# A scan over four batches: the last batch in pieces of 768 and 256 tokens, with a program of its own for the short piece

## The chip, the core and the metric

One core of a Trainium2 chip runs the whole layer in one launch. Its engines run beside each other: TensorE (PE) multiplies, VectorE (DVE) and GpSimd (POOL) work elementwise, ScalarE (ACT) does activations and copies out of PSUM, and SyncE's queue (SP) issues most DMAs. They wait for each other on semaphores. The metric is the time of one execution in microseconds, lower is better.

## What is computed

`x` has 4 batches of 1024 tokens with 64 channels. Per batch a state-space block (128 inner channels `d`, 16 states `n`) runs over the tokens, then two layer norms and projections, a residual, and an expert layer of 8 experts in which each token goes to one expert:

```python
dA = jnp.exp(d_t[..., None] * A)
h = dA * h + (d_t * u_t)[..., None] * B_t[:, None, :]      # over the tokens, per state n
y = jnp.einsum('bdn,bn->bd', h, C_t)                      # then + u * D, * silu(z), out projection
...
t = x + block(layer_norm(x)); xn = layer_norm(t)
idx = argmax(softmax(xn @ gate_w + gate_b)); pos = rank of the token within its expert
hmid = relu(einsum('ecd,edf->ecf', buf, w1) + b1); ybuf = einsum('ecf,efd->ecd', hmid, w2) + b2
out = t + ybuf[idx, pos] * prb * (pos < capacity)
```

## The kernel before

The work is a list of units, `UNITS` (L33): batches 0 to 2 whole (8 tiles of 128 tokens), batch 3 as two halves of 4 tiles. Channels lie on the 128 partitions, tokens on the free axis. `CARRY` is the number of the last unit but one; its last column of each state is copied to `hl` by ScalarE (`carry`) and starts the scan of the unit behind it.

For unit v and state n, with k = 16v + n:
- SP brings the rows B and C of the state, broadcast to all partitions, into one of four slots each (`bring_B`, `bring_C`, L326 to L338; DRAM tensor `bc_rows`, tiles `bsb` and `csb`). A B row waits until the slot's last product is done (`s_mul`), a C row until POOL's (`s_pP`). Both stand in one queue, B two states ahead of C.
- ScalarE computes `dA` (`decay`, L582), in a ring of 3.
- VectorE multiplies `Cp` (delta times u, in PSUM) with the B row into `Bp` (L1068; in the half units two states at once, `drive_pair`, L1075, which waits for both rows) and scans (L1090) into `h`, a ring of 3.
- POOL multiplies `h` with the C row into `prod` (L433), a ring of 4, and TensorE adds it to `Yp` with the identity as weights (`add_state`, L829).

The output steps of unit v, `back(v, n)` on each engine, are interleaved with the 16 states of unit v + 1: gate (L1104, `yt`), output projection (L841, L846 into `M0`), norm, transposes (L856), projection (L861), residual (L1117), transposes (L870), centring (L878), gate logits (L885), then the routing on VectorE (L1126 to L1140), the token's rank within its expert (`back` n = 15 on TensorE, L891 to L899) and its slot (L1149 to L1166). POOL then scatters the unit's rows, tile by tile, to `slots_dram` (`scatter`, L472): unit v's scatters stand between the products of unit v + 2, the scatters of unit 3 (4 tiles) behind unit 4's last product (L490).

When all scatters have landed (`b_sent`, L363), SP loads each expert's rows (L365, tiles `xe`, laid over `h`, `csb` and `bsb`), TensorE transposes them (`turn`, L971), multiplies up (L982) and down (L992), VectorE finishes the expert in nine steps (L1243 to L1257) and POOL scatters five tiles per expert to the output (L501). An expert's 5 tiles are taken as two chunks, of 3 and 2 (`CHUNKS`).

The last unit is not scattered. It is computed densely: all eight experts for its 4 tiles, with a one-hot that silences the others, in 16 blocks of an up (`dense_up`, L1009, 512 columns) and a down (`dense_down`, L1021, 4 tiles), between the chunks. Its own output steps run behind its last sum (L1026), its rank at the third chunk (L1037).

On each engine the order is the program's; nothing is reordered. Wait and signal are always semaphores.

## Time and profile before

| | us |
|---|---|
| median of 3 runs | 418.41 (416.57 to 421.34) |
| the profiled execution's own time | 418.05 |
| its span, first to last instruction | 416.3 |
| busy: PE, DVE, ACT, POOL | 339.4, 316.8, 230.2, 268.3 |

A busy share is an average over stages: the state-space units run from about 39 to 319 us, the experts from about 332 us on. What ends the waits in each stage is in the rows further down.

### The profile page before, as it was taken

The numbers are of one execution on the slowest core, as the hardware profiler recorded it, in microseconds if no ns is written. First come the engines' busy times: TensorE is split into PE (matmuls) and PEld (weight loads), VectorE is DVE, ScalarE is ACT, GpSimd is POOL, SyncE is SP. The second block draws the span as 40 slices with busy tenths as digits, with TensorE's granted clock in tenths as the row PEclk, the third lists the DMA queues.
The fourth block names the chain that finished last, engine by engine and source line by source line (L and its number), as shares of the span: only waits on it lengthen the run. The fifth ranks groups of instructions, "written<-read, shape, count | busy, mean of one in ns | idle before, by whom it ended". The sixth has DMA issues, their size and how long they took to land. (4 is left out here: it accounts for less than half of the span.)

```text
span 416.3 us, 4344 instructions
## 1 busy us (share of the span) xinstructions
PE 339.4 (82%) x1293; PEld 192.4 (46%) x1293; DVE 316.8 (76%) x350; ACT 230.2 (55%) x397; POOL 268.3 (64%) x202
## 2 busy tenths in 40 slices
PE   7823979557988799897979997977876799999980
PEld 3312423124534345643535554534333668788860
DVE  4899987999997978999796889799875127345551
ACT  5456588608776944668694646555341246545420
POOL 2527837986664777789587689668956104666572
PEclk9965898999899856889985699988699579999995
DMA  5187999989777975789784348978970720000000
GB/s 103 26 311 256 233 274 414 346 250 400 279 275 247 277 227 175 237 260 300 241 277 164 95 150 228 271 221 224 217 225 10 211 51 6 6 21 13 12 5 13
DMA packets 44306, 78.60 MB, mean 189 GB/s; under 512 B 16419, under 2 KB 22339, under 8 KB 44282
## 3 DMA queue, kind: packets, MB, share of 16 engines
q1 hardware_dynamic: 41450, 73.88, 57.3%
q0 software_dynamic: 2832, 4.44, 3.9%
q8 instruction: 10, 0.16, 0.2%
q14 instruction: 14, 0.11, 0.1%
HBM read 72.30 MB, written 7.41 MB: 191 GB/s over the span
## 5 line engine op out<-in xcount | busy, mean ns | idle before, releaser
L433 POOL TENSOR_TENSOR prod<-h,csb 128x1024 f32<-128x1024 f32 (+1 forms) x80 | 153.2, 1921 | 61.7 <-DVE h L1090 34.2
L829 PE MATMUL Yp<-prod,ident 128*128 128x512 f32 x256 | 146.3, 697 | 19.5 <-POOL prod L433 19.0
L1090 DVE TENSOR_TENSOR_SCAN h<-dA,Bp 128x1024 f32<-128x1024 f32 (+1 forms) x64 | 128.8, 2017 | 4.0 <-DVE Bp L1075 0.6
L586 ACT ACTIVATE dA<-delta,aneg 128x1024 f32<-128x1024 f32 (+1 forms) x80 | 76.7, 972 | 35.8 <-DVE h L1090 31.5
L829 PEld LDWEIGHTS Yp<-prod,ident 128*128 128x128 f32 x256 | 51.1, 219 | 84.1 <-issue 42.3
L1068 DVE TENSOR_TENSOR Bp<-Cp,bsb 128x1024 f32<-128x1024 f32 x48 | 59.1, 1232 | 5.1 <-DMA bsb<-bc_rows 3.5
L501 POOL DMA_INDIRECT out_dram<-dA,h x20 | 20.0, 1001 | 32.3 <-DVE dA L1257 27.4
L472 POOL DMA_INDIRECT slots<-rows_,slot x28 | 28.2, 1007 | 6.0 <-issue 4.9
L1075 DVE TENSOR_TENSOR Bp<-Cp,bsb 128x1024 f32<-128x1024 f32 x16 | 19.7, 1233 | 6.1 <-DMA bsb<-bc_rows 5.2
L1243 DVE TENSOR_TENSOR dA<-Bp,b2s 128x320 f32<-128x320 f32 x8 | 3.9, 492 | 26.1 <-PE Bp L992 26.1
L501 POOL DMA_INDIRECT out_dram<-dA,csb x15 | 15.3, 1022 | 10.3 <-DVE dA L1257 6.6
L982 PE MATMUL Cp<-prod,w1s 128*128 128x384 f32 (+1 forms) x64 | 21.4, 459 | 0.0
L1090 DVE TENSOR_TENSOR_SCAN h<-dA,hl,Bp 128x512 f32<-128x512 f32 x16 | 20.0, 1271 | 1.3 <-DVE Bp L1075 1.1
L992 PEld LDWEIGHTS Bp<-w2s,prod 128*128 128x128 f32 x160 | 19.0, 192 | 2.9 <-ACT prod L734 1.4
L992 PE MATMUL Bp<-w2s,prod 128*128 128x64 f32 x160 | 18.9, 273 | 0.0
L1021 PEld LDWEIGHTS M<-w2s,csb 128*128 128x128 f32 x128 | 16.3, 192 | 4.4 <-issue 4.3
L726 ACT ACTIVATE prod<-Bp 64x384 f32<-64x384 f32 (+1 forms) x16 | 6.8, 427 | 18.6 <-PE Bp L971 18.5
L743 ACT ACTIVATE csb<-Yp,b1c 128x512 f32<-128x512 f32 x16 | 11.0, 687 | 10.5 <-PE Yp L1009 10.5
L878 PEld LDWEIGHTS M<-cen,bT 64*128 64x128 f32 x64 | 11.5, 261 | 11.5 <-ACT bT L620 7.9
L1009 PE MATMUL Yp<-hxT,w1s 72*128 72x512 f32 x32 | 16.6, 599 | 0.0
L1021 PE MATMUL M<-w2s,csb 128*128 128x64 f32 x128 | 16.4, 271 | 0.0
L878 PE MATMUL M<-cen,bT 64*128 64x64 f32 x64 | 12.2, 351 | 5.1 <-ACT bT L620 5.1
(251 smaller groups left out, 533.2 us busy)
## 6 DMA issues: line engine op xcount, KB each, us to landing
bsb<-bc_rows SPq DMA_DIRECT2D x48, 512.0 KB, 5.4
csb<-bc_rows SPq DMA_DIRECT2D x48, 512.0 KB, 5.5
bsb<-bc_rows SPq DMA_DIRECT2D x32, 256.0 KB, 4.9
csb<-bc_rows SPq DMA_DIRECT2D x32, 256.0 KB, 4.3
slots<-fill POOLq DMA_DIRECT2D x1, 2600.0 KB, 23.2
...
```

What stands on the lines that cost most here:

```text
L433: po.tensor_tensor(prod[:, k % 4, c], h[:, k % 3, c], csb[:, k % CSLOTS, c], ALU.mult).then_inc(s_pP, 1)
L472: po.indirect_dma_start(slots_dram[:, :], bass.IndirectOffsetOnAxis(ap=slot[:, v % 2, t:t + 1], axis=0), rows(v)[:, t, :], None, bounds_ch ...
L501: po.indirect_dma_start(out_rows, bass.IndirectOffsetOnAxis(ap=xe[e][:, k, R_ID:R_ID + 1].bitcast(I32), axis=0), yo[:, e % 2, k, :], None, ...
L586: ac.activation(dA[:, k % 3, c], at(delta, UNITS[v][0])[:, c], ACT.Exp, scale=aneg[:, n:n + 1]).then_inc(s_dA, 1)
L829: ins = te_.matmul(Yp[:, HB[q]], idn, prod[:, k % 4, HB[q]], start=False, stop=(n == 15), skip_group_check=True)
L878: ins = te_.matmul(M1[:, t * C:(t + 1) * C], bT[0:C, (4 * q + t) * P:(4 * q + t + 1) * P], cen[:, :], start=True, stop=True)
L982: te_.matmul(Cp[:, k * HALF:k * HALF + (k1 - k0) * P], w1s[:, e, k * P:(k + 1) * P], xT[:, e % 2, k0 * P:k1 * P], start=True, stop=True).t ...
L992: ins = te_.matmul(Bp[:, HALF + k * C:HALF + (k + 1) * C], part[:, e % 2, k * P:(k + 1) * P], w2s[:, e, i, :], start=(i == 0), stop=(i == 1))
L1021: ins = te_.matmul(M0[:, t * C:(t + 1) * C], hid[:, j % 2, t * P:(t + 1) * P], w2s[:, e, part, :], start=False, stop=(j == BLOCKS - 1 and ...
L1068: ve.tensor_tensor(Bp[:, :], Cp[:, :], bsb[:, k % CSLOTS, :], ALU.mult).then_inc(s_mul, 1)
L1075: ve.tensor_tensor(Bp[:, :].rearrange("p (n l) -> p n l", n=2), Cp[:, c].unsqueeze(1).broadcast_to([P, 2, HALF]), bsb[:, k % CSLOTS:k % CS ...
L1090: ve.tensor_tensor_scan(h[:, k % 3, c], dA[:, k % 3, c], Bp[:, :] if whole else Bp[:, HB[n % 2]], hl[:, n:n + 1] if v == CARRY + 1 else 0. ...
```

## The change

`LT = 2`: the last unit is the last 2 tiles (256 tokens), the one before it 6 tiles (768). Only the last unit is dense, so the dense part's blocks have 256 columns and 2 tiles. `CARRY`'s half-filled quads are handled by `quad`, and its steps use `M0` as a second bank beside `M1`; the last unit's use `Cp` and `Yp`. The main loops end at unit 3; unit 4 is written out by hand:

- SP loads its B and C rows four states at a time into buffers that are free by then, between the rows of states 2 to 5 of unit 3.
- VectorE makes four states' products at once, POOL two states' with C, in place in `h`; TensorE adds them in pairs (`add_pair`).
- The output steps of unit 3 stand between unit 4's states where their data is expected.
- The expert rows are laid over `csb` and `bsb` alone; the memset of `xT` is behind the first product; `down(0)` is one chunk earlier.

```diff
-UNITS = [(b, 0, T) for b in range(B - 1)] + [(B - 1, 0, T // 2), (B - 1, T // 2, T // 2)]
+LT = 2
+LW = LT * P
+UNITS = [(b, 0, T) for b in range(B - 1)] + [(B - 1, 0, T - LT), (B - 1, T - LT, LT)]
...
+        rows_B = [four(x) for x in (trel[:, :], tabs[:, :], ex[:, :], delta[:, 0, :])]
+        rows_C = [four(x) for x in (te[:, :], u[:, 0, :], bcs[:, 0, :], bcs[:, 1, :])]
...
+        def ring(q):
+            return (N * LAST - 3 + q) % 3
...   (SP)
+            def bring_four(q):
+                b, c = UNITS[LAST][0], span(LAST)
+                for dst, sems, r in ((rows_B[q], qb_in, 4 * q), (rows_C[q], qc_in, N + 4 * q)):
+                    sp.dma_start(dst, bc_rows[b, r:r + 4, c].unsqueeze(0).broadcast_to([P, 4, LW])).then_inc(sems[q], 16)
...
+                    if v == CARRY and n == 2:
+                        sp.wait_ge(f_du, B)
+                        sp.wait_ge(s_dA, N * CARRY)
+                        sp.wait_ge(s_sum, N * (CARRY - 1) + 1)
+                    if v == CARRY and 2 <= n < 6:
+                        bring_four(n - 2)
...   (POOL)
+            def products(p):
+                k, w = N * LAST + 2 * p, slice(p % 2 * 2 * LW, (p % 2 + 1) * 2 * LW)
+                buf = h[:, ring(p // 2), w]
+                pool.wait_ge(qc_in[p // 2], 16)
+                pool.wait_ge(s_scan, k + 2)
+                po.tensor_tensor(buf, buf, rows_C[p // 2].rearrange("p n l -> p (n l)")[:, w], ALU.mult).then_inc(s_pP, 2)
+            back(CARRY, 13)
+            for p in range(N // 2):
+                scatter(CARRY - 1, p, p + 1)
+                products(p)
+                if p == 0:
+                    pool.wait_ge(s_sum, N * LAST)
+                    pool.wait_ge(s_pP, N * LAST + 2)
+                    po.memset(xT[C:P, :, :], 0.0).then_inc(e_zero, 1)
+                    pool.wait_ge(e_zero, 1)
+            back(LAST, 13)
+            scatter(CARRY, 0, UNITS[CARRY][2])
...   (ScalarE, behind unit 3)
+            for n in range(8):
+                decay_last(n)
+            carry(N - 1)
+            for n in range(8, 12):
+                decay_last(n)
+            back(CARRY, 2)
+            back(CARRY, 3)
+            for n in range(12, N):
+                decay_last(n)
+            for n in (5, 6, 8, 9, 10, 11, 13, 14, 15):
+                back(CARRY, n)
...   (TensorE, behind unit 3)
+            def add_pair(p):
+                k, c = N * LAST + 2 * p, span(LAST)
...
+                pe.wait_ge(s_pP, k + 2)
+                for i in range(2):
+                    ins = te_.matmul(Yp[:, c], idn, h[:, ring(p // 2), (p % 2 * 2 + i) * LW:(p % 2 * 2 + i + 1) * LW],
+                                     start=False, stop=(p == 7 and i == 1), skip_group_check=True)
+                ins.then_inc(s_sum, 2)
+            add_state(CARRY, 15)
+            back(CARRY, 1)
+            add_pair(0)
+            add_pair(1)
+            back(CARRY, 4)
+            back(CARRY, 5)
+            add_pair(2)
+            back(CARRY, 6)
...
+            add_pair(6)
+            add_pair(7)
+            back(CARRY, 15)
+            for n in (1, 4, 6, 8, 10, 12, 15):
+                back(LAST, n)
...   (VectorE)
+            def drive_four(q):
+                k, c = N * LAST + 4 * q, span(LAST)
+                dve.wait_ge(s_scan, k)
+                dve.wait_ge(qb_in[q], 16)
+                ve.tensor_tensor(four(Bp[:, :]), Cp[:, c].unsqueeze(1).broadcast_to([P, 4, LW]), rows_B[q],
+                                 ALU.mult).then_inc(s_mul, 4)
+            def scan_last(n):
+                k, q, w = N * LAST + n, n // 4, slice(n % 4 * LW, (n % 4 + 1) * LW)
+                if n % 4 == 0:
+                    if q < 3:
+                        dve.wait_ge(s_pP, N * LAST - 2 + q)
+                    else:
+                        dve.wait_ge(s_sum, N * LAST + 4)
+                    dve.wait_ge(s_mul, k + 4)
+                dve.wait_ge(s_hl, max(n + 1, N - 2 + min(q, 2)))
+                dve.wait_ge(s_dA, k + 1)
+                ve.tensor_tensor_scan(h[:, ring(q), w], dA[:, ring(q), w], Bp[:, w], hl[:, n:n + 1], ALU.mult,
+                                      ALU.add).then_inc(s_scan, 1)
```

SP's queue where unit 3 begins, before: rows of 1024 for unit 2's last states, then unit 3's rows, each 512 wide.

```order
L330 DMA bsb<-bc_rows 128x1024
L337 DMA csb<-bc_rows 128x1024 x2
L330 DMA bsb<-bc_rows 128x512 x2
L337 DMA csb<-bc_rows 128x512
L330 DMA bsb<-bc_rows 128x512
L337 DMA csb<-bc_rows 128x512
L330 DMA bsb<-bc_rows 128x512
L337 DMA csb<-bc_rows 128x512
L330 DMA bsb<-bc_rows 128x512
```

And in the change, from the same place:

```order
L363 DMA bsb<-bc_rows 128x1024
L370 DMA csb<-bc_rows 128x1024 x2
L363 DMA bsb<-bc_rows 128x768 x2
L370 DMA csb<-bc_rows 128x768
L363 DMA bsb<-bc_rows 128x768
L370 DMA csb<-bc_rows 128x768
L363 DMA bsb<-bc_rows 128x768
L370 DMA csb<-bc_rows 128x768
L363 DMA bsb<-bc_rows 128x768
L381 DMA trel<-bc_rows 128x4x256
L381 DMA te<-bc_rows 128x4x256
L370 DMA csb<-bc_rows 128x768
```

Unit 3's rows are 768 wide, and from its third state on two loads of 4 x 256 for unit 4 stand behind each state's pair, for four states.

POOL through unit 4, before: scatters of unit 2 (`slots<-rows_,slot`) between the first products, then unit 3's four scatters and the memset behind the last product.

```order
L433 TENSOR_TENSOR prod<-h,csb 128x512
L472 DMA slots<-rows_,slot 5120x130
L433 TENSOR_TENSOR prod<-h,csb 128x512
L472 DMA slots<-rows_,slot 5120x130
L433 TENSOR_TENSOR prod<-h,csb 128x512 x6
L457 TENSOR_TENSOR earlier<-earlier,oh 128x64
L461 COPY rows_<-ids 128x4
L433 TENSOR_TENSOR prod<-h,csb 128x512 x3
L472 DMA slots<-rows_,slot 5120x130 x4
L492 MEMSET prod 64x1280
L457 TENSOR_TENSOR earlier<-earlier,oh 128x8x4
```

In the change, from the last product of unit 3 on:

```order
L478 TENSOR_TENSOR prod<-h,csb 128x768 x3
L502 TENSOR_TENSOR earlier<-earlier,oh 128x64
L506 COPY rows_<-ids 128x6
L517 DMA slots<-rows_,slot 5120x130
L541 TENSOR_TENSOR h<-h,te 128x512
L550 MEMSET prod 64x1280
L517 DMA slots<-rows_,slot 5120x130
L541 TENSOR_TENSOR h<-h,te 128x512
...
L517 DMA slots<-rows_,slot 5120x130
L541 TENSOR_TENSOR h<-h,bcs 128x512
L502 TENSOR_TENSOR earlier<-earlier,oh 128x8x6
L517 DMA slots<-rows_,slot 5120x130 x6
```

Every one of the eight products now stands behind a scatter; the memset is behind the first, and six scatters of unit 3 follow the last.

VectorE in the middle of unit 4, before (products of two states, scans of 512, the output steps of unit 3):

```order
L1075 TENSOR_TENSOR Bp<-Cp,bsb 128x1024
L1090 SCALAR_TENSOR_TENSOR h<-dA,hl,Bp 128x512
L1107 TENSOR_REDUCE bs<-sq 128x4
L1090 SCALAR_TENSOR_TENSOR h<-dA,hl,Bp 128x512
L1075 TENSOR_TENSOR Bp<-Cp,bsb 128x1024
L1090 SCALAR_TENSOR_TENSOR h<-dA,hl,Bp 128x512 x2
L1075 TENSOR_TENSOR Bp<-Cp,bsb 128x1024
L1090 SCALAR_TENSOR_TENSOR h<-dA,hl,Bp 128x512 x2
L1075 TENSOR_TENSOR Bp<-Cp,bsb 128x1024
```

And in the change:

```order
L1203 SCALAR_TENSOR_TENSOR h<-dA,hl,Bp 128x256 x2
L1190 TENSOR_TENSOR Bp<-Cp,tabs 128x1024
L1203 SCALAR_TENSOR_TENSOR h<-dA,hl,Bp 128x256
L1228 TENSOR_REDUCE bs<-sq 128x6
L1203 SCALAR_TENSOR_TENSOR h<-dA,hl,Bp 128x256
L1231 TENSOR_TENSOR n<-M,bs 128x6x64
L1203 SCALAR_TENSOR_TENSOR h<-dA,hl,Bp 128x256 x2
L1190 TENSOR_TENSOR Bp<-Cp,ex 128x1024
L1203 SCALAR_TENSOR_TENSOR h<-dA,hl,Bp 128x256 x2
L1238 TENSOR_TENSOR rows_<-M,xs_in 128x6x64
```

One product makes four states, the scans are 256 wide, and the norm step (`n<-M,bs`) of unit 3 has come to VectorE.

## Rows read from the trace of the kernel before

**Rows 1.** Busy us (instructions) of each engine by stretch; then PEclk, DMA share, GB/s.
```profile
240.00:279.00 39.00, 31.96 (x150) 17.50 (x148) 34.44 (x46) 22.16 (x64) 30.07 (x27) 0.97 0.80 227
332.00:339.00 7.00, 5.77 (x19) 3.40 (x20) 2.17 (x12) 3.43 (x9) 0.00 (x0) 0.59 0.48 117
339.00:390.00 51.00, 51.00 (x334) 41.21 (x335) 24.39 (x58) 26.89 (x52) 27.13 (x28) 1.00 0.04 11
```
**Rows 2.** Groups by shape, 60 to 240 us: busy us, mean ns, idle before.
```profile
L433 POOL TENSOR_TENSOR prod<-h,csb 128x1024 f32<-128x1024 f32 x42 | 98.7, 2353 | 41.7 <-DVE h L1090 24.1 <-issue 9.9 <-DMA csb<-bc_rows 7.1
...
L1090 DVE TENSOR_TENSOR_SCAN h<-dA,Bp 128x1024 f32<-128x1024 f32 x41 | 93.7, 2286 | 2.5
```
**Rows 3.** VectorE in unit 3: timeline (start, us), then groups, 240 to 279 us.
```profile
240.34 1.23 DVE L1075 TENSOR_TENSOR Bp<-Cp,bsb 128x1024 f32<-128x1024 f32 x1
...
279.00 1.23 DVE L1075 TENSOR_TENSOR Bp<-Cp,bsb 128x1024 f32<-128x1024 f32 x1
...
L1090 DVE TENSOR_TENSOR_SCAN h<-dA,Bp 128x512 f32<-128x512 f32 x16 | 19.1, 1212 | 1.0 <-DVE Bp L1075 0.6 <-ACT hl L591 0.2
L1075 DVE TENSOR_TENSOR Bp<-Cp,bsb 128x1024 f32<-128x1024 f32 x9 | 11.1, 1233 | 2.6 <-DMA bsb<-bc_rows 2.1
```
**Rows 4.** Timeline of POOL: two scatters of unit 3, then unit 4's end.
```profile
257.49 1.01 POOL L472 DMA_INDIRECT slots<-rows_,slot  x1 [0.17 <-issue]
...
259.96 1.01 POOL L472 DMA_INDIRECT slots<-rows_,slot  x1 [0.17 <-issue]
...
316.33 1.26 POOL L433 TENSOR_TENSOR prod<-h,csb 128x512 f32<-128x512 f32 x1 [0.54 <-issue]
318.17 1.01 POOL L472 DMA_INDIRECT slots<-rows_,slot  x1 [0.58 <-issue]
...
322.03 0.98 POOL L472 DMA_INDIRECT slots<-rows_,slot  x1 [0.30 <-issue]
323.05 1.16 POOL L492 MEMSET prod<- 64x1280 f32 x1
```
**Rows 5.** SP's first load of expert rows, and all loads to landing.
```profile
324.31 2.08 SPq L365 DMA_DIRECT2D h<-slots  x4
...
DMA to landing us min/median/max: 3.1/6.4/7.2
```
**Rows 6.** Timeline of VectorE: slots of unit 3, gate product of unit 4.
```profile
316.40 0.18 DVE L1155 TENSOR_TENSOR M<-M,oh 128x32 f32<-128x32 f32 x1
...
317.25 0.16 DVE L1166 TENSOR_TENSOR slot<-M,bs 128x4 int32<-128x4 f32 x1
...
318.81 0.69 DVE L1104 TENSOR_TENSOR yt<-Yp,sz 128x512 f32<-128x512 f32 x1 [1.39 <-PE Yp L829]
```
**Rows 7.** TensorE: first expert transpose (timeline), then rows of the critical chain.
```profile
331.90 0.85 PE L971 MATMUL Bp<-ident,h 128*64 128x128 f32 x3
...
382.53 0.89 PE M L1021 x8
...
384.62 0.86 PE Yp L1009 x2
...
388.69 2.19 PE Bp L992 x20
```
**Rows 8.** Timeline of POOL: its ten last scatters to the output.
```profile
395.95 0.97 POOL L501 DMA_INDIRECT out_dram<-dA,csb  x1 [2.42 <-DVE dA L1257]
397.22 1.29 POOL L501 DMA_INDIRECT out_dram<-dA,csb  x1 [0.30 <-issue]
...
408.03 0.97 POOL L501 DMA_INDIRECT out_dram<-dA,bsb  x1 [0.30 <-issue]
```
**Rows 9.** DMA totals of full stretches: 68 to 78, 326 to 331, 82 to 86 us.
```profile
DMA packets 1167, 4.19 MB, mean 419 GB/s; under 512 B 143, under 2 KB 143, under 8 KB 1167
...
DMA packets 2840, 1.44 MB, mean 289 GB/s; under 512 B 65, under 2 KB 2840, under 8 KB 2840
...
DMA packets 1995, 0.66 MB, mean 166 GB/s; under 512 B 1802, under 2 KB 1991, under 8 KB 1995
```

More of the change, by code:

```diff
@@ L643, in back @@
                                   bias=float(E * CAP)).then_inc(b_base, 1)
+                if n == (15 if v == CARRY else 13) and not last(v):
+                    act.drain()
+                    if v >= 2:
+                        act.wait_ge(b_sent, sent(v - 1))
+                    for t in range(nt):
+                        ins = ac.activation(rows(v)[:, t, 0:C], cg[:, t, :], ACT.Copy, scale=bs[:, 12, t:t + 1])
+                    ins.then_inc(b_h3, 1)
             act_set()
```

277 lines of the change are left out of this document (157 added, 120 removed).

## The prediction

> **What bounds the kernel now.** I read the busy time by stretch first. Before the experts the work is a sequence of units (a batch, or half of the last one). In unit 3 (240 to 279 us) VectorE is busy for 34.4 of 39 us and POOL for 30.1 [rows 1]; unit 4 (279 to 317 us) looks alike. The reader should see that no engine is full, but that VectorE is near it, with POOL close behind. From 339 to 390 us TensorE is busy for 51.0 of 51.0 us at a granted clock of 1.00: the expert part is TensorE's. Between them, 317 to 332 us, is one dependent chain: unit 4's output rows are finished step by step, while POOL scatters unit 3's rows and SP loads the experts' rows back.
>
> Then the chain of waits and the end. TensorE starts on the experts at 331.90 (I call this M). Its work on the seventh expert ends at 388.69 + 2.19 = 390.88, VectorE finishes that expert, and POOL starts its ten last scatters at 395.95, about 1.28 apart, the last one ending at 409.00 [rows 7, 8]. The span ends at 416.3. So the end is M, plus 59.0 of TensorE, plus 25.4 of tail.
>
> **The change part by part.**
>
> *Unit 3, 512 to 768 wide.* The scan takes 2.29 at 1024 and 1.21 at 512, so 1.75 at 768 [rows 2, 3]. VectorE's product into PSUM takes 1.23 at 1024 [rows 3]; the gate product, which has one operand and no result in PSUM, takes 0.69 at 512 [rows 6], so I take 0.95 at 768. Before, unit 3 took from 240.34 to 279.00, 38.7 us: 8 paired products (9.8), 16 scans (19.1), and 9.8 of unit 2's output steps, gaps and waits, of which 2.1 were waits for bsb rows [rows 3]. After: 16 x 0.95 + 16 x 1.75 + 9.8 + 8 more gaps of 0.1 = 53.8, less the 2.1, since single rows are let out one slot at a time instead of in pairs: 51.7. Unit 4 starts at 292.0. POOL does not hold it: its product takes 1.27 at 512 and 2.35 at 1024, so 1.8, and with a scatter (1.01 + 0.2) 3.0 a state for the first eight, against VectorE's 2.8 plus the output steps [rows 2, 4].
>
> *The preloads.* Eight DMAs of 512 KB in 1 KB packets go out between the rows of states 2 to 5 of unit 3, on SP's queue. What is queued behind them are the rows of states 3 onwards, for which VectorE (bsb) and POOL (csb) wait. No row of before has 1 KB packets. The stretches where the queue is full bound them: 4 KB packets at 419 GB/s, 520-byte ones at 289 GB/s, 256-byte ones at 166 GB/s [rows 9]. A linear cost per packet between the first two gives 47 ns on each of 16 engines, 350 GB/s, so 3.0 us for each step of two DMAs; a state's own two rows (786 KB) take 1.9. A state lasts about 3.2 us with its share of output steps, so the backlog grows by 4 x (3.0 + 1.9 - 3.2) = 6.8 us. A bsb row may go out once its slot's last reader is done, three states (9.6 us) ahead; with some 3.5 for an unhurried landing that leaves 6. I take no stall; at 289 GB/s it is 3 us, at 166 GB/s 14 us.
>
> *Unit 4, 512 to 256 wide.* VectorE: 4 products of 1.23, 16 scans of about 0.67 (the same line through 2.29 and 1.21), and nine output steps of unit 3, about 18 to 20 us. POOL is longer: eight products of 128x512 (1.27 each) alternate with unit 2's eight scatters; before, product and scatter together have a pitch of 2.47 [rows 4]. The first product needs two scans: 292.0 + 1.3 + 1.4 = 294.7, ends at 296.0; the memset that was in the tail is now here (1.16, 1.3 with its wait [rows 4]): 297.3; seven more pairs, 17.3: the last product ends at 314.6. Before it ended at 316.33 + 1.26 = 317.59. So halving unit 4 is bought mostly for nothing: POOL's scatters set its length.
>
> *From the last product to M.* Six tiles of unit 3 (before four) must be scattered before the first expert's rows can be loaded, and their slots are now computed behind unit 4's sum. Sum of the last pair 0.9 (at half the clock), rank matmuls 0.6, slots 1.0 (316.40 to 317.41 [rows 6]), 0.8 until the first scatter starts (318.17 [rows 4]), five pitches of 1.29, landing 2.3 after the last one's start (322.03, and SP goes on at 324.31 [rows 4, 5]), and the first load, 3.1 at least [rows 5]. 314.6 + 0.9 + 0.6 + 1.0 + 0.8 + 6.4 + 2.3 + 3.1 = 329.7 for M, against 331.90. Unit 4's own chain took 13.1 from the gate product (318.81) to M with four tiles; with two I estimate 11 including its rank matmuls, now ahead of the experts: 315.6 + 11 = 326.6, hidden by 3 us. The gain is 2.2.
>
> *The dense part, four tiles to two.* Per block TensorE does an up (0.86) and a down (0.89) [rows 7]; columns and tiles halve, so 0.43 and 0.44. Ahead of the seventh expert's down stand 11 ups and 9 downs: 4.7 + 4.0; the bias rows, the transposes, unit 4's rank and the second transpose, which waited for ScalarE, give about 1.3 more (estimate). 10.0 in all, uncovered, since TensorE was full. POOL then is close: eight experts of five scatters at 1.28 are 52 us from about M + 14, so M + 66, while the forecast has POOL end at M + 49 + 5.1 + 13.1 = M + 67. One more microsecond off TensorE would give nothing. The tail of 25.4 stays.
>
> *Sum:* 2.2 + 10.0 = 12.2, against the profiled execution: a span of 404.1, and 418.05 - 12.2 = 405.9 for its time, which lies 0.4 under the median of the runs. I predict **406**.
>
> *A rule on the clock.* TensorE had a granted clock of 0.59 from 332 to 339 us, behind a stretch in which it stood idle between short steps; then 1.00 [rows 1]. The Trainium skill, TensorE: Matmul & The Clock Gate, section "Part 1: The HAM clock gate (the "warmup" mystery)", says that an idle array drops to half its clock until it has been kept busy. By that rule unit 4, whose sums are now half as wide, is colder than before. What it would do here is the second rival.
>
> **The rivals.**
>
> 1. *The preloads delay unit 3's rows.* For it: the rows now in flight are wider, and VectorE already waited 2.1 us on bsb in this stretch [rows 3]. Against: 520-byte packets moved at 289 GB/s. From 3 to 14 us of stall: 409 to 420. Chance 0.18, about evenly on either side of 1%.
> 2. *The hand-written order of unit 4 stalls.* VectorE's residual step (between scans 9 and 10) waits for TensorE's six projections, which stand behind the sum of POOL's third pair. I have it ready about when VectorE comes; POOL's slack behind VectorE is 3 us. At half the clock each of TensorE's steps there doubles, some 5 us over the chain; less the slack, and with unit 4's own chain past the loads, 2 to 5 us: 408 to 411. Chance 0.14.
> 3. *POOL becomes the bound of the experts.* If its scatters take 1.4 instead of 1.28 once eight experts follow without a break, 40 of them cost 5 us: 409 to 411. For it: some took 1.26 to 1.29 instead of 0.97. Chance 0.12.
> 4. *Slower than before.* The DMA engines take per packet and not per byte: a 1 KB packet costs what a 4 KB one does (156 ns), each preload step takes 10 us, and the stall is 4 x (10 + 1.9 - 3.2) - 6 = 29: 435. It decides against the change from 105 ns a packet (155 GB/s) on. Against: 256-byte packets reached 166 GB/s, 25 ns each. Chance 0.06.
>
> **How the numbers follow.** Forecast 0.50, at 403.5 to 408; its spread is the unmeasured sizes (768, 256) and the first load, about a microsecond each. The range reaches over rivals 2 and 3 and the lower part of 1: 403.5 to 413. More than 1% (what a measurement here can tell) faster is below 414.2: 0.50 + 0.14 + 0.12 + 0.08 = 0.84. Within 1%: the rest of rival 1, 0.10. Slower: 0.06.
>
> **What would show it.** Unit 4's first product at 292 (later, with waits for bsb rows behind the preloads: rival 1). POOL with hardly a gap between unit 4's first and last product, which ends near 315 (gaps that end on VectorE's scans: rival 2). The first expert transpose near 330, released by the load and not by TensorE's chain. Ups and downs of 0.43, and 6.6 us from one expert's down to the next. POOL's last scatter 67 behind M (a POOL without gaps from the second expert on: rival 3). The prediction is wrong if unit 3 takes more than 54 us, or if less than 8 us come out of the expert part.

## The result, and the profile after

The changed kernel takes 416.92 us (median of 42 runs, 410.70 to 422.26), the kernel before 421.34 (42 runs, 416.07 to 426.56). The ratio is 0.9905, with a 95% interval of 0.9875 to 0.9934: about 1% faster. Executions of one kernel spread over some 3%, so medians here are of all of them, and ratios and intervals of those within 1.5% of its fastest; e2's profile is of a slower one. The forecast was 406 (403.5 to 413), 3% faster. The profiled execution has a span of 411.5 us against 416.3, so 4.8 us less where 12.2 were forecast.

The stretches of the kernel after, in the columns of [rows 1]. Unit 3 begins at 233.3 us here, unit 4 at 295.8, the experts (M) at 336.85.

```profile
240.00:292.00 52.00, 38.59 (x145) 24.43 (x144) 38.85 (x36) 22.04 (x57) 30.67 (x22) 0.78 0.78 256
315.00:330.00 15.00, 12.26 (x53) 9.27 (x51) 4.39 (x20) 3.89 (x15) 7.76 (x9) 0.50 0.04 12
330.00:340.00 10.00, 4.79 (x25) 3.55 (x26) 2.83 (x17) 2.15 (x8) 1.90 (x2) 0.50 0.59 161
340.00:385.00 45.00, 44.34 (x290) 37.54 (x289) 23.32 (x54) 25.53 (x56) 25.70 (x26) 0.99 0.14 36
```

Two things strike. In unit 3 VectorE is busy for 38.9 of 52 us, where it had 34.4 of 39: something holds it up. And from 315 to 340 us TensorE has half its clock (0.50), where the kernel before had 0.77 from 315 to 332 us and 0.59 from 332 to 339 [rows 1].

VectorE in unit 3, timeline and then groups (busy, mean ns, idle time before), the answer to [rows 3]:

```profile
233.26 0.97 DVE L1184 TENSOR_TENSOR Bp<-Cp,bsb 128x768 f32<-128x768 f32 x1
234.32 1.75 DVE L1214 TENSOR_TENSOR_SCAN h<-dA,Bp 128x768 f32<-128x768 f32 x1
...
261.15 0.97 DVE L1184 TENSOR_TENSOR Bp<-Cp,bsb 128x768 f32<-128x768 f32 x1 [4.35 <-DMA bsb<-bc_rows]
...
269.15 0.97 DVE L1184 TENSOR_TENSOR Bp<-Cp,bsb 128x768 f32<-128x768 f32 x1 [5.09 <-DMA bsb<-bc_rows]
...
295.80 1.23 DVE L1190 TENSOR_TENSOR Bp<-Cp,trel 128x1024 f32<-128x1024 f32 x1
...
L1214 DVE TENSOR_TENSOR_SCAN h<-dA,Bp 128x768 f32<-128x768 f32 x16 | 28.0, 1751 | 1.8 <-DVE Bp L1184 0.8 <-ACT hl L658 0.6 <-POOL prod L478 0.2
L1184 DVE TENSOR_TENSOR Bp<-Cp,bsb 128x768 f32<-128x768 f32 x16 | 15.5, 967 | 10.3 <-DMA bsb<-bc_rows 9.9
```

Scan and product have the forecast sizes (1.75 and 0.97), but VectorE waits 9.9 us for B rows. SP's own timeline shows what goes with it: behind the first preloads an issue takes up to 3.4 us, where it took 0.32 at 234 us.

```profile
239.12 1.48 SPq L370 DMA_DIRECT2D csb<-bc_rows  x1
...
244.29 3.05 SPq L370 DMA_DIRECT2D csb<-bc_rows  x1
...
252.37 3.37 SPq L370 DMA_DIRECT2D csb<-bc_rows  x1
```

From the last product to the experts, timelines of POOL, TensorE, VectorE and SP, the answers to [rows 4 to 7]:

```profile
314.97 1.27 POOL L541 TENSOR_TENSOR h<-h,bcs 128x512 f32<-128x512 f32 x1
...
317.44 1.27 POOL L541 TENSOR_TENSOR h<-h,bcs 128x512 f32<-128x512 f32 x1
...
324.81 1.00 POOL L517 DMA_INDIRECT slots<-rows_,slot  x1 [1.72 <-DVE slot L1287]
...
331.23 0.97 POOL L517 DMA_INDIRECT slots<-rows_,slot  x1 [0.30 <-issue]
...
315.79 2.73 PE L971 MATMUL M<-ggw,bT 64*128 64x8 f32 x12
318.44 3.78 PE L1119 MATMUL Yp<-h,ident 128*128 128x256 f32 x8
...
336.85 0.82 PE L1057 MATMUL Bp<-ident,csb 128*64 128x128 f32 x3 [1.97 <-DMA csb<-slots]
...
323.89 0.17 DVE L1287 TENSOR_TENSOR slot<-M,bs 128x6 int32<-128x6 f32 x1
...
333.49 4.19 SPq L410 DMA_DIRECT2D csb<-slots  x6
```

The slots are ready at 324.06, 5.4 us behind the last product. TensorE's gate products and the last two pairs, at half clock, stand in between. The experts, in the chain of work that ended last, answer to [rows 7]:

```profile
370.29 0.43 PE Yp L1095 x2
370.73 2.18 PE Bp L1078 x20
372.91 0.45 PE M L1107 x4
...
377.32 2.18 PE Bp L1078 x20
...
383.91 2.19 PE Bp L1078 x20
```

An up is 0.43, a down 0.45, one expert's down follows the other by 6.6 us, and the seventh ends at 386.10, M + 49.25 (before: M + 59.0). POOL's scatters to the output, the first of the first expert, the first of the second, and the last:

```profile
350.95 0.97 POOL L559 DMA_INDIRECT out_dram<-dA,csb  x1 [18.75 <-DVE dA L1401]
...
358.22 0.97 POOL L559 DMA_INDIRECT out_dram<-dA,csb  x1 [1.03 <-DVE dA L1401]
...
403.05 0.97 POOL L559 DMA_INDIRECT out_dram<-dA,bsb  x1 [0.30 <-issue]
```

From 358.22 on POOL has only the 0.30 us between two scatters: five scatters last 6.6 us, as long as an expert on TensorE. The last ten run from 390.21 to 404.02, and the span ends 7.5 behind.

### The profile page after: what moved, and what is told of

The parts are those of the page before. It is cut to its first block and busy times, and to the rows that moved or that the text cites. A ratio compares the mean times of both kernels' runs of the same rounds, so it can differ in the third digit from the quotient of the medians.

```text
span 411.5 us, 4213 instructions
## 1 busy us (share of the span) xinstructions
PE 315.6 (77%) x1257; PEld 187.5 (46%) x1257; DVE 318.1 (77%) x355; ACT 224.6 (55%) x398; POOL 271.0 (66%) x196
## 5 line engine op out<-in xcount | busy, mean ns | idle before, releaser
L478 POOL TENSOR_TENSOR prod<-h,csb 128x1024 f32<-128x1024 f32 (+1 forms) x64 | 141.9, 2220 | 64.9 <-DVE h L1214 29.0
L907 PE MATMUL Yp<-prod,ident 128*128 128x512 f32 (+1 forms) x256 | 131.7, 648 | 25.6 <-POOL prod L478 25.5
L1214 DVE TENSOR_TENSOR_SCAN h<-dA,Bp 128x1024 f32<-128x1024 f32 (+1 forms) x64 | 137.7, 2152 | 4.8 <-DVE Bp L1184 0.8
L1184 DVE TENSOR_TENSOR Bp<-Cp,bsb 128x1024 f32<-128x1024 f32 (+1 forms) x64 | 74.6, 1166 | 15.6 <-DMA bsb<-bc_rows 13.6
L559 POOL DMA_INDIRECT out_dram<-dA,csb x30 | 30.7, 1022 | 28.3 <-DVE dA L1401 21.0
L903 PE MATMUL Yp<-u,diagD 128*128 128x512 f32 (+1 forms) x16 | 12.2, 907 | 2.4 <-ACT xnT L580 2.4
L1119 PE MATMUL Yp<-h,ident 128*128 128x256 f32 x32 | 11.3, 495 | 2.8 <-POOL h L541 2.7
L1068 PEld LDWEIGHTS Cp<-prod,w1s 128*128 128x128 f32 x64 | 11.3, 199 | 3.4 <-issue 0.6
L559 POOL DMA_INDIRECT out_dram<-dA,bsb x10 | 9.8, 979 | 3.0 <-issue 3.0
L1203 DVE TENSOR_TENSOR_SCAN h<-dA,hl,Bp 128x256 f32<-128x256 f32 x16 | 11.0, 732 | 0.4
```

What stands on the lines that cost most here:

```text
L478: po.tensor_tensor(prod[:, k % 4, c], h[:, k % 3, c], csb[:, k % CSLOTS, c], ALU.mult).then_inc(s_pP, 1)
L559: po.indirect_dma_start(out_rows, bass.IndirectOffsetOnAxis(ap=xe[e][:, k, R_ID:R_ID + 1].bitcast(I32), axis=0), yo[:, e % 2, k, :], None, ...
L903: te_.matmul(Yp[:, c], diagD[:, :], u[:, b % 2, c], start=True, stop=False, skip_group_check=True)
L907: ins = te_.matmul(Yp[:, c], idn, prod[:, k % 4, c], start=False, stop=(n == 15), skip_group_check=True)
L1068: te_.matmul(Cp[:, k * HALF:k * HALF + (k1 - k0) * P], w1s[:, e, k * P:(k + 1) * P], xT[:, e % 2, k0 * P:k1 * P], start=True, stop=True).t ...
L1119: ins = te_.matmul(Yp[:, c], idn, h[:, ring(p // 2), (p % 2 * 2 + i) * LW:(p % 2 * 2 + i + 1) * LW], start=False, stop=(p == 7 and i == 1) ...
```

## The time by pieces, in every run

The same five pieces, read from the timeline of each profiled execution: the first scan of unit 3; from there to unit 4's first product (in brackets VectorE's waits for B rows); from there to POOL's last product; from there to unit 3's slots; from the slots to M; from M to the last output scatter. Some 7.5 us follow (e11: 6.8). "From unit 3 on" is the span less the first column, and the last column the median time beside that of the kernel before on the same chip.

| run | unit 3 begins | unit 3 | unit 4 | slots | to M | to last scatter | from unit 3 on | median, before |
|---|---|---|---|---|---|---|---|---|
| before | 241.66 | 37.3 (2.1) | 38.6 | -0.2 | 14.5 | 77.1 | 174.6 | |
| after | 234.32 | 61.5 (9.9) | 22.9 | 5.4 | 12.8 | 67.2 | 177.2 | 416.9, 421.3 |
| e1 a quarter of the bytes | 238.09 | 50.1 (0) | 22.9 | 4.0 | 12.8 | 66.8 | 164.1 | 406.8, 419.6 |
| e2 packed | 240.20 | 54.1 (4.0) | 24.7 | 4.0 | 12.7 | 67.2 | 170.1 | 408.2, 419.6 |
| e3 late | 240.83 | 51.0 (0) | 22.9 | 3.0 | 12.7 | 66.8 | 164.0 | 408.4, 419.6 |
| e4 ScalarE's queue | 240.71 | 60.3 (0) | 22.9 | 3.8 | 12.8 | 67.0 | 174.3 | 415.5, 419.6 |
| e5 after, again | 235.78 | 60.0 (10.0) | 22.9 | 4.0 | 12.8 | 66.8 | 174.1 | |
| e6 late, order | 240.68 | 52.0 (0.8) | 22.9 | 1.5 | 13.0 | 67.2 | 164.0 | 405.2, 419.6 |
| e7 e6 and zeros | 233.85 | 50.3 (0) | 22.9 | 1.4 | 13.0 | 67.1 | 162.3 | 399.9, 419.6 |
| e8 before and zeros | 240.48 | 37.7 (2.5) | 38.2 | -0.2 | 15.7 | 77.4 | 176.1 | 416.3, 419.6 |
| e9 spread | 241.39 | 54.7 (4.6) | 22.9 | 3.0 | 12.8 | 66.9 | 167.7 | 412.0, 418.3 |
| e10 late, half dense | 238.42 | 50.9 (0) | 22.9 | 3.0 | 12.7 | 66.2 | 163.3 | 407.2, 418.3 |
| e11 late, no scatters | 239.92 | 51.8 (0) | 20.0 | 3.5 | 12.9 | 67.3 | 162.3 | 402.5, 418.3 |
| e12 zeros everywhere | 236.26 | 50.1 (0) | 23.0 | 1.7 | 16.0 | 65.4 | 163.6 | 405.5, 418.3 |
| e13 before, again | 239.87 | 40.4 (1.8) | 38.8 | -0.2 | 14.9 | 77.3 | 178.6 | |
| e14 before, again | 241.46 | 37.8 (2.7) | 38.8 | -0.2 | 16.3 | 77.6 | 177.5 | |
| e15 after, again | 241.02 | 58.9 (8.9) | 22.9 | 3.6 | 12.8 | 67.5 | 173.2 | |
| e16 e7, zeros ahead of M | 240.03 | 50.1 (0) | 22.9 | 1.4 | 13.8 | 65.5 | 161.3 | 403.8, 420.8 |
| e17 e7 again | 239.77 | 50.1 (0) | 22.9 | 1.4 | 13.0 | 67.1 | 161.9 | 403.6, 421.7 |
| e18 e6 again | 242.36 | 51.3 (0.3) | 23.0 | 1.6 | 12.8 | 67.0 | 163.2 | 406.1, 421.7 |

The 4.8 us by which the span is shorter in the first profile of the change than in that of before are -7.3 (unit 3 begins earlier) + 8.5 (units 3 and 4: 84.4 against 75.9) + 3.8 (last product to M: 18.1 against 14.3) - 9.8 (from M on).

## Experiments

**e1, e2: bytes or packets.** e1 loads only one of four rows, e2 takes them from a copy in which four lie behind each other.

```diff
-  sp.dma_start(dst, bc_rows[b, r:r + 4, c].unsqueeze(0).broadcast_to([P, 4, LW]))
+  sp.dma_start(dst[:, 0:1, :], bc_rows[b, r:r + 1, c].unsqueeze(0).broadcast_to([P, 1, LW]))      # e1
+  sp.dma_start(dst.rearrange("p n l -> p (n l)"),
+               bc_last[r:r + 4, :].rearrange("n l -> (n l)").unsqueeze(0).broadcast_to([P, 4 * LW]))  # e2
```

> Of each group of four preloaded rows only the first is loaded (eight DMAs of 128 KB instead of 512 KB; the rest of the buffers keeps what they held, so unit 4's result is not the reference's). The number of DMAs, their place on SP's queue and every other instruction stay. Theory A (the bytes of the preloads hold up the rows of unit 3): VectorE's waits for bsb rows in unit 3 fall from 13.6 us to 2 to 4, unit 3 (its first 768-wide scan to the first 1024-wide product of unit 4) from 61 to about 51 us, and the time falls by 9 to 11 us, to 0.975 of the changed kernel's or less. Rival B (the waits on SP ahead of the preloads, or the issue of eight more DMAs, hold up the rows): the waits stay near 10 us and the time within 3 us of the changed kernel.

> Unit 4's part of the rows is also stored once in an array of its own (one more DMA of 32 KB), where four rows lie behind each other, so that a preload is 128 packets of 4 KB instead of 512 packets of 1 KB. Bytes, places and waits stay. If the packets cost (47 ns or more for 1 KB against 156 ns for 4 KB on an engine): 4 MB move in 10 us instead of 12 to 14, the bsb waits fall by 2 to 4 us from 13.6 and the time by as much. If only bytes count, nothing changes (within 1 us). If a small packet costs nearly what a large one does, the waits vanish and the time falls by 10 us.

e1: unit 3 takes 50.1 us with no wait for B rows; ratio to the kernel before 0.973 (0.966 to 0.981). (The 13.6 us in its expectation are the kernel's whole wait for B rows; 9.9 lie in unit 3.) So the waits of unit 3 come from the packets and bytes of the preloads, not from SP's waits ahead of them and not from the number of DMAs. e2: the same bytes in a quarter of the packets cost 4.0 us of waits instead of 9.9, more than the 2 to 4 us expected, and unit 3 takes 54.1; ratio 0.967 (0.959 to 0.975, from two of its executions). So more than half of the stall goes with the number of packets: 7.4 of 11.4 us against the first profile, 6.0 of 10.0 against the mean of the changed kernel's three. None of e2's preload issues took over 0.61 us. Its unit 4 is 1.8 us longer (24.7): TensorE had 0.50 of its clock there from 297 to 305 us, and VectorE waited 0.95 and 1.61 us behind TensorE's steps. What the queue moved, in e2 from 240 to 258 us:

```profile
DMA packets 1880, 5.79 MB, mean 322 GB/s; under 512 B 247, under 2 KB 266, under 8 KB 1878
```

**e3, e9: where the preloads stand.** The changed kernel has a step of two DMAs behind states 2, 3, 4, 5; e9 behind 2, 5, 8, 11; e3 behind 8, 12 and twice behind 15.

```diff
-                    if v == CARRY and 2 <= n < 6:
-                        bring_four(n - 2)
+                    if v == CARRY and n in (8, 12):       # e3; e9: n in (2, 5, 8, 11), (n - 2) // 3
+                        bring_four(n // 4 - 2)
...
+            bring_four(2)                                 # e3, behind unit 3's rows
+            bring_four(3)
```

> The same preloads later: the first group goes out behind state 8 of unit 3, the second behind state 12, the third and fourth behind state 15, where unit 4 runs and loads nothing else. Theory A (too many bytes in too short a stretch): each 1 MB has four states (13 us) to itself or an empty queue, the bsb waits fall from 13.6 us to 2 to 5, unit 4's third and fourth products wait for nothing (they come 10 and 15 us after the loads), and the time falls by 8 to 10 us. Rival: what the rows of unit 3 lose is the same wherever the preloads stand, then waits of 4 to 6 us stay in unit 3, and two groups that arrive in unit 4 move a stall there.

> The preloads behind states 2, 5, 8 and 11 of unit 3 instead of 2, 3, 4 and 5: the same 16.8 MB in unit 3 in all, a 1 MB step every three states. In the changed kernel the eight went out from 234.7 to 252.3 us and VectorE waited 9.9 us in unit 3. If the burst is the cause (each row has 9.6 us from its issue to its use, and only a backlog longer than that shows), the waits fall to 0 to 3 us and the time lies within 2 us of the late preloads (0.975 of the kernel before). If the whole of unit 3 has too many bytes for its time (16.8 MB at the 300 to 320 GB/s that the changed kernel's DMA engines reached there are 54 us, against 51), 3 to 6 us of waits stay.

e3 has no wait for B rows and unit 3 takes 51.0; ratio 0.978 (0.970 to 0.986). Its last two steps go out from 278.7 to 286.3 us, behind unit 3's last rows; 0.6 of their 2 MB still move in unit 4, which takes the same 22.9. e9 keeps 4.6 us of B waits, on its third and fourth step, ratio 0.989 (0.980 to 0.998): 16.8 MB in 51 us are 329 GB/s, and e9 reached 289 from 243 to 293 us. In e3, from 288 to 292 us, nothing but preloads was under way:

```profile
DMA packets 628, 0.62 MB, mean 156 GB/s; under 512 B 19, under 2 KB 628, under 8 KB 628
```

628 packets on 16 engines in 4 us are 102 ns each, where the prediction took 47. But that isn't the price of such a packet everywhere. Stretches of e3 and of the changed kernel (engines' busy time, PEclk, DMA share, GB/s), the first of each with preloads almost alone:

```profile
286.00:288.00 2.00, 0.98 (x1) 0.50 (x2) 1.90 (x6) 0.20 (x1) 1.84 (x2) 0.60 1.10 344
288.00:292.00 4.00, 4.00 (x22) 2.38 (x21) 3.13 (x10) 3.80 (x12) 3.14 (x4) 0.50 1.08 156
```

```profile
238.00:240.00 2.00, 2.00 (x11) 2.00 (x11) 2.00 (x2) 0.00 (x0) 1.04 (x2) 0.50 1.06 325
246.00:248.00 2.00, 2.00 (x5) 1.18 (x4) 1.97 (x2) 1.85 (x8) 0.72 (x2) 0.50 0.86 148
254.00:256.00 2.00, 1.28 (x6) 0.56 (x5) 1.80 (x2) 0.98 (x3) 1.84 (x2) 1.00 0.52 165
236.00:266.00 30.00, 24.48 (x86) 16.41 (x84) 20.84 (x17) 12.57 (x30) 16.92 (x12) 0.67 0.86 267
```

The same kind of packet moved at 325 to 344 GB/s and, moments later, at 148 to 156. From 254 to 256 us the DMA engines were half idle while SP stood in the 3.37 us of one issue. So two things go with the lost time, slow transfers and an SP that can't issue, and no run separates them. Over 30 us of rows and preloads the changed kernel reached 267 GB/s (286 and 285 in its other two profiles), e2 360 from 242 to 272.

**e4: another queue.** ScalarE issues the preloads instead of SP, at the same states.

```diff
-                    sp.dma_start(dst, bc_rows[b, r:r + 4, c] ...).then_inc(sems[q], 16)
+                    act.dma_start(dst, bc_rows[b, r:r + 4, c] ...).then_inc(sems[q], 16)   # in ScalarE's loop, behind decay(v, n + 2)
```

> The same eight preloads at the same states, issued by ScalarE on its own queue instead of by SP between the rows. If the order on SP's queue is the cause (a row waits for the preloads queued ahead of it, SP sits in their issue), the rows pass them: bsb waits below 5 us, time 8 us less. If the DMA engines' throughput is the cause, both queues share the same 16 engines, the waits stay at 8 to 14 us, and ScalarE's decays come late besides wherever an issue blocks: time between 3 us less and 5 us more.

The B rows now pass the preloads (no wait), but the stall has only moved. (The preloads also go out later, the first 5.7 us behind unit 3's first scan; SP, which runs ahead, issued it 0.4 behind.) ScalarE's queue in e4:

```profile
256.29 4.92 ACTq L761 DMA_DIRECT2D bcs<-bc_rows  x1
...
261.31 4.25 ACTq L761 DMA_DIRECT2D delta<-bc_rows  x1
265.58 3.86 ACTq L761 DMA_DIRECT2D bcs<-bc_rows  x1
269.49 0.59 ACT L672 ACTIVATE bT<-M 65x512 f32<-65x512 f32 x1 [7.20 <-issue]
```

ScalarE sits in the issue, copies out of PSUM come late, TensorE and then VectorE wait 8.8 us for them at 275 us. Unit 3 takes 60.3, the ratio is 0.990 (0.986 to 0.994), that of the changed kernel. What the DMA engines moved meanwhile, the same 1 KB packets on one queue and rows on the other:

```profile
256.00:272.00 16.00, 4.39 (x17) 2.69 (x16) 9.65 (x8) 3.64 (x9) 10.98 (x8) 0.71 1.05 400
```

400 GB/s for 16 us: the packets as such are not slow. The slow stretches above are ones in which SP's queue held little but preloads, though not all of those are slow; why is open.

**e6: from the last product to the slots.** e3, and besides:

```diff
             add_pair(6)
+            back(CARRY, 15)
             add_pair(7)
-            back(CARRY, 15)
...
+            back(CARRY, 15)
             back(LAST, 0)
-            back(CARRY, 15)
```

> The late preloads of the third run, and besides the rank matmuls of unit 3 ahead of unit 4's last pair on TensorE, its slots ahead of unit 4's gate product on VectorE. With late preloads alone the slots were done 3.0 us behind POOL's last product, and 5.4 in the changed kernel, whose TensorE ran at half its clock there. Theory: that part is TensorE's queue (four matmul passes of a pair, 1.1 us at full and 1.9 at half clock, then the gate product); now the slots come 1 to 1.5 us behind the last product, M 1.5 to 2.5 us earlier against it (14 us behind it), and the time falls by 1.5 to 2.5 against late preloads. Rival: unit 4's own chain, which starts 1 us later, becomes what the experts wait for; then M does not move.

The slots come 1.5 us behind the last product instead of 3.0, as expected. The ratio is 0.970 (0.961 to 0.980), its median 3.2 us below e3's, which ran on another chip; from unit 3 on the two profiles are equal (164.0), e6 having waited 0.8 for a B row. The piece is shown, its worth in the time is not resolved.

**e10: is POOL the bound of the experts?** e3 with only one of unit 4's two tiles in the dense products (the other's result is left out).

```diff
-  te_.matmul(Yp[:, j % 2 * HALF:j % 2 * HALF + LW], w1s[...], hxT[0:HX, :], ...)
+  te_.matmul(Yp[:, j % 2 * HALF:j % 2 * HALF + P], w1s[...], hxT[0:HX, 0:P], ...)
-                for t in range(LT):
+                for t in range(1):
```

> Late preloads, and only one of unit 4's two tiles goes through the dense products (ups of 128 columns instead of 256, downs of one tile; the second tile's result is left out). It takes another 11 x 0.22 + 9 x 0.22 = 4.4 us off TensorE ahead of the last expert. If POOL's 40 scatters bound the experts (as the prediction had it: one more microsecond off TensorE gives nothing), M to the last scatter stays at 66 to 67 us and the time is that of the late preloads. If TensorE is still the bound, M to the last scatter falls to 62 to 63 and the time by 4 to 5 us.

M to the last scatter is 66.2 against 66.8: of 4.4 us taken off TensorE (an estimate from the ups and downs left out) 0.6 show; ratio 0.979 (0.971 to 0.988), e3's. POOL's scatters in e10, first and last of 40:

```profile
341.67 0.97 POOL L561 DMA_INDIRECT out_dram<-dA,csb  x1 [18.29 <-DVE dA L1403]
342.95 0.97 POOL L561 DMA_INDIRECT out_dram<-dA,csb  x1 [0.30 <-issue]
...
393.19 0.97 POOL L561 DMA_INDIRECT out_dram<-dA,bsb  x1 [0.31 <-issue]
```

Behind the first none waits for work: 39 pitches in 51.5 us, 1.32 each. The 0.6 are about the one wait of 1.03 us ahead of the second expert, which e10 no longer has.

**e11: what sets unit 4's length?** e3 with the scatters left out of POOL's loop, and out of the count that the expert rows wait for.

```diff
             for p in range(N // 2):
-                scatter(CARRY - 1, p, p + 1)
                 products(p)
```

> Late preloads, and unit 2's eight scatters, which stand between POOL's products of unit 4, are left out (its rows don't reach the experts). From unit 4's first product to POOL's last took 22.9 us with them. If POOL sets that length, it falls to what VectorE needs: 4 x 1.23 + 16 x 0.67 and 1.7 to 2.9 of output steps of unit 3, some 18 to 20 us, and the time falls by 3 to 5 us against late preloads. If VectorE or TensorE sets it, it stays at 22 to 23.

Unit 4 falls from 22.9 to 20.0 us, ratio 0.964 (0.955 to 0.974); from unit 3 on it is 162.3 against e3's 164.0, less than the 3 to 5 us expected. POOL's products now wait for VectorE's scans, which they didn't with the scatters. POOL set the length; VectorE stands 2.9 us behind.

**e5, e13, e14, e15: how far executions differ ahead of unit 3.** Both kernels as they are.

> The changed kernel itself, a second profiled execution. In the first one unit 3 began at 234.3 us, in the kernel before at 241.7, though everything ahead of unit 3 is the same work. Theory: that start hangs on TensorE's granted clock in two stretches (140 to 160 us and 215 to 240 us: 0.83 and 0.84 in the changed kernel's profile, 0.58 and 0.59 in that of before), which differs from one execution to the next. Then this execution has 0.83 and 0.6 to 0.85, begins unit 3 at 234 to 242, spends 58 to 63 us in it whenever it begins, and its span is 411 to 419, later by about what unit 3 begins later. Rival: the changed program itself moves the start (its instructions lie elsewhere in memory), then it is within 1 us of 234.3 again.

> The kernel before, a second profiled execution. Its instructions up to unit 3 are the same as the changed kernel's, with the same waits. If the start of unit 3 is a matter of the execution, it lies anywhere in 234 to 245 us here (first scan; 241.66 in the first profile), together with TensorE's clock in 140 to 160 and 215 to 240 us. If it belongs to the kernel, it is within 1.5 us of 241.7, and the changed kernel's 234.3 and 235.8 are its own too. From unit 3's first scan to the end 174.6 us, as in the first profile.

> The kernel before, a third profiled execution, read as the second one: the start of unit 3 in 234 to 245 if it is a matter of the execution, 241.7 within 1.5 if it belongs to the kernel; from there to the end 174 to 176 us.

> The changed kernel, a third profiled execution. From unit 3's first scan to the end it took 177.2 and 174.1 us in the first two. If the start is a matter of the execution, it lies anywhere in 234 to 245 us; if it belongs to the kernel, at 234 to 236 again.

Every engine's instructions up to unit 3 are the same in both kernels (unit 3's own first rows and decays, ahead of its first scan, are wider), yet it begins at 234.3, 235.8 and 241.0 us in the changed kernel and 241.7, 239.9 and 241.5 in the one before. The third profile of the changed kernel settles the rival: the start is a matter of the execution, and it isn't the kernel's own 234. Whether the changed kernel begins it earlier on average (237.0 against 241.0 here) three profiles of each don't tell. Three expectations missed: e5's span is 409.9, not 411 to 419, and from unit 3 on e13 and e14 took 178.6 and 177.5, not 174 to 176. TensorE's clock in 215 to 240 us goes with it in part (before, after, e15):

```profile
215.00:240.00 25.00, 25.00 (x72) 13.73 (x72) 19.48 (x25) 15.44 (x29) 19.55 (x11) 0.59 0.42 137
```

```profile
215.00:240.00 25.00, 20.62 (x79) 11.13 (x79) 22.85 (x29) 14.29 (x26) 21.36 (x12) 0.84 0.57 187
```

```profile
215.00:240.00 25.00, 25.00 (x71) 13.57 (x71) 19.58 (x27) 15.95 (x29) 19.68 (x11) 0.59 0.51 179
```

From unit 3 on the change brings 2.1 us on the mean of three profiles each (176.9 less 174.8). The medians differ by 4.4; the 2.3 between are within what three profiles of each can miss.

**e7, e8, e12, e16, e17, e18: an idle TensorE.** At 142.65 us of the kernel before TensorE had waited 2.2 us for ScalarE, and its next steps ran at half clock (`add_state`, four matmuls in 1.88 us ahead of it, three in 2.93 behind):

```profile
137.52 1.88 PE L829 MATMUL Yp<-prod,ident 128*128 128x512 f32 x4
...
142.65 1.49 PE L878 MATMUL M<-cen,bT 64*128 64x64 f32 x8 [2.19 <-ACT bT L620]
144.07 2.93 PE L829 MATMUL Yp<-prod,ident 128*128 128x512 f32 x3
```

These kernels do products of zeros there, into the open sum `Yp`, which they don't alter.

```diff
+                    if v in (1, 2) and n in (10, 11):          # e7, e8, e16; e12: also 3 each at n = 5, 6
+                        idle(8 if n == 10 else 4, Yp[:, 0:P])  # matmuls of fill, 128x128
...
                 back(LAST, n)
+                idle(10 if n in (12, 15) else 4, Cp[:, HALF:HALF + P], True)   # e12
+            idle(6, Cp[:, HALF:HALF + P], True)                # e16, once, ahead of turn(0)
```

> Like the run before it, and TensorE also does 8 and 4 products of zeros (128x128, added into the open sum Yp, which they leave as it is) ahead of the gate steps 10 and 11 of units 1 and 2, where it waited 2.2 us for ScalarE and fell to half its clock behind that. If idling is what takes the clock away there, the clock in 140 to 160 and 215 to 240 us is 0.9 or more, unit 3 begins at 232 to 235 us in every execution, and the time falls by 5 to 7 us against the run before. If it isn't the idling (the clock is taken away whatever TensorE does), the clock stays at 0.6 to 0.8 and the time rises by up to 1 us.

> The kernel before with the same products of zeros in units 1 and 2 and nothing else. What the clock costs ahead of unit 3 has no part in the change, so this kernel should win the same 5 to 7 us (0.984 to 0.988 of the kernel before), with unit 3's first product at 232 to 234 us instead of 240.3; if the clock is no matter of idling, it stays at 240 and the ratio is 1.00.

The clock came back: 140 to 160 us, e7 and then e8, where before had 0.58.

```profile
140.00:160.00 20.00, 17.20 (x76) 1.00 0.76 237
```

```profile
140.00:160.00 20.00, 18.34 (x81) 1.00 0.71 231
```

But in e8 no gain shows (0.999, 0.993 to 1.004), and unit 3 began at 240.5. It had 0.83 in 120 to 140 us, where the kernel before has 1.00. Its first zeros stand at 142.4, so they didn't take that away; e9, without zeros, has 0.91 there. e7 had 0.960 (0.952 to 0.969). To see whether that was luck, e7 and e6 ran again, side by side:

> The version with late preloads, ranks ahead of the last pair and products of zeros ahead of steps 10 and 11 of units 1 and 2, once more: its first four executions had 398 to 401 us, but the version that only adds six products of zeros ahead of the experts had 402 to 407. If the zeros in units 1 and 2 bring 5 us by themselves, it is 398 to 401 again and 5 us below the version without them, which runs beside it. If the first four were lucky in the start of unit 3 (233.9 there, 240.0 in the other), the two versions lie within 2 us of each other, at 401 to 405.

> The version with late preloads and ranks ahead of the last pair, without products of zeros, once more and beside the one with them: 403 to 406 as in its first executions, ratio 0.965 to 0.973 of the kernel before.

403.6 (ratio 0.970, 0.958 to 0.981) and 406.1 (0.976, 0.966 to 0.987), unit 3 at 239.8 and 242.4. The difference of the first pair of medians (5.3 us) has come down to 2.5, between the 2 and the 5 us of the two cases; the intervals overlap, and e18 is itself a little above what was expected of it. The traces say where e7 was lucky: its VectorE comes to state 8 of unit 1, ahead of the first zeros, at 130.0 us, e17's at 134.3. That is 4.3 of the 5.9 us between their starts of unit 3. From that scan to unit 3 the five kernels with zeros (e12 has six of them ahead of it) take 103.9 to 108.7 us (mean 106.0), the fifteen profiles without 103.2 to 110.7 (mean 107.7). That the zeros of units 1 and 2 win time isn't shown; if they do, it is some 2 us and not 5 to 7.

> The version with late preloads, ranks ahead of the last pair and products of zeros ahead of the gate steps of units 1 and 2 (0.960 of the kernel before), with more products of zeros: three each ahead of steps 5 and 6 in units 1 and 2 (where the same kernel before fell to half clock at 126 us), six at the end of unit 3, and 4 to 10 between unit 4's own output steps up to the experts. Unit 3 begins at 233 to 234 in every execution, TensorE's clock from the last product to M rises from 0.67 to 0.9 or more and in the first 8 us of the experts from 0.73 to 1.00, which brings the first expert's scatters 1 to 2 us forward: 1 to 2 us less than the version without, 398 us. If these zeros stand in the way of real work instead, unit 4's chain or M comes later and the time rises by 1 to 2 us.

> The fastest version so far (late preloads, ranks ahead of the last pair, products of zeros in units 1 and 2 ahead of steps 10 and 11 only) and six products of zeros between unit 4's rank matmuls and the first expert transpose, where TensorE waits 4 us for the experts' rows. The version with zeros between all of unit 4's steps had the full clock in the first 8 us of the experts and M to the last scatter 65.4 instead of 67.1 us, but M came 3.1 us later, since unit 4's chain was held up. Here that chain is left alone: if six products (2.6 us at half clock) are enough for the clock to come back, M stays 13 us behind the slots and the last scatter comes at M + 65.5 to 66.5, 1 us less in the end. If they are too few, nothing changes (M + 67.1).

e12: TensorE had the full clock in the first 8 us of the experts (1.00, in e7 0.73), and M to the last scatter fell from 67.1 to 65.4. But its zeros stood in the way of unit 4's chain, M came 16.0 behind the slots instead of 13.0, and the ratio was 0.974 (0.966 to 0.982), its median 405.5 where 398 was expected. e16, with six products in the one place where TensorE waits for loads, kept the 65.5 and lost only 0.8 ahead of M: 161.3 us from unit 3 on, the least of all, 1.0 less than e7 and 0.6 less than e17, in one profile each. Its time, 403.8 (0.972, 0.951 to 0.992), had unit 3 at 240.0. The best versions, e7, e16 and e17, lie at 0.960 to 0.972, below both kernels; only e16's interval reaches the changed kernel's.

## Why the prediction was wrong

**The preloads: here it failed.** The step that failed is "I take no stall": 3.0 us for a step of two DMAs, at 350 GB/s and 47 ns for a 1 KB packet, from a line between 4 KB packets at 419 GB/s and 520-byte ones at 289 [rows 9]. With a state's own rows that is 1.83 MB in 4.9 us, 374 GB/s. SP's one queue reached 267 in the first profile and 286 and 285 in the others. Put into the prediction's own backlog, a step and its rows take 6.9 or 6.4 us, and the backlog is 4 x (6.9 - 3.2) = 14.8 or 4 x (6.4 - 3.2) = 12.8, less 6 that the slots cover: about 9 or 7 us (an estimate). Measured: waits of 8.9 to 10.0, and a unit 3 of 58.9 to 61.5 against e1's 50.1, so 8.8 to 11.4. That the preloads in this place are the cause e1 and e3 show: with a quarter of their bytes, or with the same bytes later, the waits are 0. That it isn't a fixed cost of a 1 KB packet e4 shows, with 400 GB/s on two queues.

The first rival had the outcome, a stall of 3 to 14 us and a time of 409 to 420, at a chance of 0.18. The sum took one price per packet, which rows of steady stretches gave, and asked neither how it changes when preloads stand alone in the queue (156 GB/s in e3) nor how long SP sits in an issue (3.4 us). Why both happen is open. All 128 partitions read the same row here, as in the 4 KB rows, which are fast; the 520-byte packets are different rows of DRAM. The Trainium skill, DMA: Bandwidth & Descriptors, section "Why small descriptors are slow (HBM only)", gives each packet a fixed cost of about three bus cycles beside the eight of 256 bytes. By these figures that is a tenth for 1 KB (an estimate); the stretches at 344 and 400 GB/s agree with a cost so small, those at 148 to 156 aren't explained by it, and the measurement decides.

**Unit 3 without the stall: right.** 51.7 forecast; 50.1 to 52.0 where the preloads don't disturb.

**Unit 4: right.** From its first product to the last one 22.6 forecast, 22.9 to 23.0 measured in every profile with the scatters but e2's (24.7), with POOL at a pitch of 2.47. That POOL and not VectorE sets it, e11 shows.

**From the last product to M: missed by 3.0 us in the first profile (18.1 against 15.1), 1.3 to 1.7 in the other two.** From the slots on it is right, 12.8 against 12.6. The term "sum of the last pair 0.9 (at half the clock)" was mis-sized: a pair takes 1.13 at full and 1.9 at half clock, and at half clock the gate products and the pair ahead of it were late too, so that two pairs stood there (x8, 3.78). This is the second rival's mechanism, in another place than I put it: not between scans 9 and 10, where VectorE waited 0.28, but behind the last product. (In e2's profile it also lengthened unit 4, by 1.8.) TensorE had 0.90 from 292 to 315 us, busy for 19.1 of 23, and 0.50 from there on; its longest gap from 299 us to the fall at 314 was 1.3, so short gaps between steps went ahead of the fall and no long one.

**The experts: right in size.** 10.0 forecast, 9.8 measured; 0.43 and 0.45, 6.6 from down to down. "POOL then is close" also held, M + 67.2 against 67, and closer than I had it: POOL has no gap from the second expert on, which was the sign I gave for rival 3, and e10 shows that a TensorE faster by 4.4 us brings 0.6. TensorE and POOL are level. The rival's price didn't come: it wanted 1.4 for a scatter, and it is 1.32 to 1.34 over 40 of them. Two terms of M + 67 also missed and made up for each other: from TensorE's seventh expert to POOL's last ten 4.1 instead of 5.1, and the ten themselves 13.8 instead of 13.1.

**The fourth rival** put its turning point at 105 ns a packet (155 GB/s). By the prediction's own sum it lies lower: 4 x (5.85 + 1.9 - 3.2) - 6 is the whole gain of 12.2, and 5.85 us for a step are 91 ns (180 GB/s). Its mechanism, one price per packet whatever its size, isn't there: 1 KB packets reach 344 GB/s at times, where 156 ns each would give 105.

**The sum.** From unit 3 on I forecast a gain of 12.2. Without the stall (e3) it is 174.6 - 164.0 = 10.6 against the first profile of before and 12.9 against the mean of its three (176.9); with the stall it is 2.1 on the mean of three each. That the first profile showed 4.8 is chance: 7.3 us of early start hid 2.5 us of loss. Of the two signs of being wrong the first came, a unit 3 of more than 54 us (61.5), and not the second (9.8 came out of the experts).
